# Causal attention on one core: rows normalised by GpSimd before their transposes, output projection in the transposes' banks, product with v in parts

**Profile.** How to read it: one execution, slowest core, us unless ns; L and a number is a source line. 1 busy time by engine, 2 the same in 40 slices (tenths; PEclk the granted TensorE clock), 3 DMA queues, 4 the chain that set the end, 5 groups by cost and what they waited for, 6 DMA issues and landing times. The chain is left out here.

```text
span 6420.6 us, 71259 instructions
## 1 busy us (share of the span) xinstructions
PE 4151.8 (65%) x22532; PEld 1927.3 (30%) x22532; DVE 4477.1 (70%) x7016; ACT 4424.7 (69%) x3439; POOL 1418.0 (22%) x1211
## 2 busy tenths in 40 slices
PE   6888888888888888744454545454544545454446
PEld 4555555555555555521011111110310101111104
DVE  5555555555545555559898898986599898989865
ACT  3444444444444444328999999999289999999992
POOL 0000000000000000004444444442044444444420
PEclk9999999999999999866676677776766777767767
DMA  1000000000000000028888888887288889888871
GB/s 33 5 5 5 5 5 5 4 5 5 5 5 5 5 5 2 3 74 168 186 184 181 184 179 186 186 179 157 102 165 184 182 184 188 176 187 185 181 158 56
DMA packets 137164, 628.41 MB, mean 98 GB/s; under 512 B 28038, under 2 KB 66120, under 8 KB 66632
## 3 DMA queue, kind: packets, MB, share of 16 engines
q0 software_dynamic: 73728, 536.90, 41.7%
q1 hardware_dynamic: 63048, 86.55, 3.9%
HBM read 65.30 MB, written 21.23 MB: 13 GB/s over the span
## 5 line engine op out<-in xcount | busy, mean ns | idle before, releaser
L1244 DVE SCALAR_TENSOR_TENSOR b_tiles<-b_ra_rep,b_cap,psum 128x1024 f32<-128x1024 f32 x1024 | 1260.4, 1270 | 248.4 <-PE psum L1475 235.0
L562 DVE CUSTOM_DVE_ANT_0 a_srow<-psum,a_bias 128x512 f32<-128x512 f32 (+3 forms) x1280 | 729.0, 607 | 554.9 <-PE psum L732 527.2
L1475 PE MATMUL psum<-b_qT,b_kT 126*128 126x512 bf16 x2048 | 766.8, 486 | 499.5 <-DVE b_tiles L1244 496.0
L635 ACT ACTIVATE a_pT<-psum 128x512 f32<-128x512 f32 (+3 forms) x848 | 439.8, 548 | 926.4 <-PE psum L743 924.1
L1488 PE MATMUL psum<-b_tiles,b_v_aug 128*32 128x512 f32 x2464 | 449.4, 814 | 681.2 <-ACT b_tiles L1388 681.1
L1251 DVE TENSOR_SCALAR b_tiles<-b_tiles 128x2048 f32<-128x2048 f32 x512 | 667.1, 1303 | 5.5
L732 PE MATMUL psum<-a_k,a_q 64*128 64x512 f32 (+3 forms) x2560 | 637.2, 576 | 36.1 <-DVE a_cmax L562 22.2
L743 PE MATMUL psum<-ident,a_srow 128*128 128x128 f32 x4352 | 615.9, 280 | 44.2 <-ACT a_pT L635 36.9
L648 ACT ACTIVATE a_srow<-a_srow,a_nmax 128x1536 f32<-128x1536 f32 (+15 forms) x512 | 610.3, 1198 | 33.1 <-DVE a_nmax L568 30.1
L199 POOL MEMSET ffn_rank<- 128x1 f32 x16 | 0.7, 99 | 2701.2 <-POOLq L74 2701.2
L1388 ACT ACTIVATE b_tiles<-b_tiles,b_sc 128x4096 f32<-128x4096 f32 x154 | 585.5, 3802 | 5.1
(11 more groups left out here) (213 smaller groups left out, 5936.7 us busy)
## 6 DMA issues: line engine op xcount, KB each, us to landing
b_tiles<-b_tiles POOLq DMA_DIRECT2D x308, 1024.0 KB, 12.5
X<-b_tiles POOLq DMA_DIRECT2D x204, 1024.0 KB, 13.0
b_ra_rep<-ra_scratch SPq DMA_DIRECT2D x32, 1024.0 KB, 6.6
x_scratch<-X SPq DMA_DIRECT2D x8, 1024.0 KB, 10.5
kv_scratch<-b_tiles SPq DMA_DIRECT2D x4, 2048.0 KB, 8.8
X<-x_scratch SPq DMA_DIRECT2D x8, 1024.0 KB, 9.4
X<-in_x_dram SPq DMA_DIRECT2D x4, 1024.0 KB, 9.7
a_wqk<-in_wqk_dram SPq DMA_DIRECT2D x32, 128.0 KB, 2.6
```

The source lines that it names most:

```text
L562: nc.vector.tensor_tensor_reduce(out=srow[:, n % ROWS, h, a:z], in0=bank(c % 2 * 2 + h, 0, z - a), in1=bias[:, h, off + a:off + z], scale= ...
L1244: nc.vector.scalar_tensor_tensor(out=a[:, s * HALF:(s + 1) * HALF], in0=ra_rep[:, j, s * HALF:(s + 1) * HALF], scalar=cap[:, j, k:k + 1], ...
L1475: last = nc.tensor.matmul(half_ps(s)[:, i * BANK:(i + 1) * BANK], kT[:, j, k * P:(k + 1) * P], qT[:, j, cs], start=True, stop=True)
```

**Timings so far.**

| | before |
|---|---|
| median of 3 runs | 6423.55 us |
| profiled execution | 6422.4 us, span 6420.6 us |
| TensorE matmuls, whole span | 4151.8 us (65%) |
| VectorE, ScalarE, GpSimd, whole span | 4477.1 us (70%), 4424.7 us (69%), 1418.0 us (22%) |
| first attention, 220 to 2700 us (2480 us): TensorE | 2159.16 us busy, granted clock 0.98 |
| the same stretch: VectorE, ScalarE, GpSimd | 1265.99, 1101.29, 0.42 us busy |
| one head pair, 1030 to 1194 us (164 us): TensorE, VectorE, ScalarE | 144.94, 82.96, 72.40 us busy |

**Reference program.**

```python
scale = DH ** -0.5
bias = slope[:, None, None] * (pos[:, None] - pos[None, :])
scores = jnp.einsum('bihd,bjhd->bhij', q, k) * scale + bias[None]
scores = jnp.where(causal[None, None], scores, jnp.float32(-1e+30))
attn = jax.nn.softmax(scores, axis=-1)
out = jnp.einsum('bhij,bjhd->bihd', attn, v).reshape(b, n, H * DH)
return out @ Wo + bo        # added to x
```

**Change tried.** GpSimd multiplies each row of exponentials by 1/z in place, one head of a tile at a time, and the transposes wait for that. VectorE takes the reciprocals one head at a time, the first in the middle of its step and the second at the end. zrep, zT, their identity products and the scaling of oT are gone; ScalarE copies oT out of bank 6. The output projection writes to a bank of the transposes' ring and VectorE adds it to X from there. The product with v comes in parts of four key tiles between the slots of scores, and each eviction to pT waits for the part that has read its place. The transposes alternate between the two heads. VectorE evicts every fourth entry of the ring and the projections, where it evicted every third. The four value blocks are spread over steps 0 and 1, and the first slot of scores waits for two of the four copies of q.

```diff
@@ -384,41 +384,56 @@
     slots = [[(a, min(a + BANK, (it + 1) * P)) for a in range(0, (it + 1) * P, BANK)] for it in tiles]
     slot0 = [sum(len(c) for c in slots[:n]) for n in range(TB + 1)]
     NSL = slot0[TB]
     NVE = 4
-    blocks = [[(h, a, min(a + 4, it + 1)) for h in range(2) for a in range(0, it + 1, 4)] for it in tiles]
-    evac0 = [NVE + sum(len(c) for c in blocks[:n]) for n in range(TB + 1)]
-    NEV = evac0[TB]
+    groups = [[(a, min(a + 4, it + 1)) for a in range(0, it + 1, 4)] for it in tiles]
+    parts = [[(a, min(a + 4, 2 * ib + 2)) for a in range(0, 2 * ib + 2, 4)] for ib in reversed(range(NIB))]
+    part0 = [sum(len(c) for c in parts[:k]) for k in range(NIB + 1)]
+    NPA = part0[NIB]
     ROWS = 3
     LAG = 2
     STEPS = TB + 4
     PROJ = ["q3", "k0", "k1", "k2", "k3", "q2", "q1", "q0"]
     NPR = len(PROJ)
-    on_dve = [e % 3 == 2 for e in range(NEV)]
+    def order(n):
+        m, k = n - LAG, (n - 4) // 2
+        s = [("S", i) for i in range(len(slots[n]))] if n < TB else []
+        t = [("T", i) for i in range(len(groups[m]))] if 0 <= m < TB else []
+        a = [("A", i) for i in range(len(parts[k]))] if n >= 4 and n % 2 == 0 else []
+        seq = []
+        for i in range(max(len(s), len(t), len(a), 1)):
+            seq += s[i:i + 1]
+            if i == 0 and n >= 5 and n % 2:
+                seq += [("O", k)]
+            seq += a[i:i + 1] + t[i:i + 1]
+            if n < 2 and i % 2:
+                seq += [("V", 2 * n + i // 2)]
+        if a:
+            seq += [("C", k)]
+        if n >= TB:
+            seq += [("P", 2 * (n - TB)), ("P", 2 * (n - TB) + 1)]
+        return seq
+    ring = []
+    for n in range(STEPS):
+        for what, i in order(n):
+            ring += {"T": [("T", n - LAG, i, 0), ("T", n - LAG, i, 1)], "V": [("V", i)], "O": [("O", i)]}.get(what, [])
+    NEV = len(ring)
+    place = {entry: e for e, entry in enumerate(ring)}
+    on_dve = [entry[0] == "O" or e % 4 == 3 for e, entry in enumerate(ring)]
+    tile_end = [place["T", n, len(groups[n]) - 1, 1] + 1 for n in range(TB)]
     def count(upto):
         return sum(on_dve[:upto])
     n_dve = count(NEV)
     n_act = NEV - n_dve
-    def order(n):
-        s = [("S", i) for i in range(len(slots[n]))] if n < TB else []
-        t = [("T", i) for i in range(len(blocks[n - LAG]))] if 0 <= n - LAG < TB else []
-        x = []
-        if n == 0:
-            x = [("V", i) for i in range(NVE)]
-        if n >= 4:
-            x = [("O", (n - 5) // 2) if n % 2 else ("A", (n - 4) // 2)]
-        if n >= TB:
-            x += [("P", 2 * (n - TB)), ("P", 2 * (n - TB) + 1)]
-        parts = max(len(s), len(x), 1)
-        seq = []
-        for i in range(parts):
-            seq += s[i:i + 1] + x[i:i + 1] + t[i * len(t) // parts:(i + 1) * len(t) // parts]
-        return seq
     with ExitStack() as ctx:
         def sb(n, shape, dt=F32):
...
-        def evacuate(eng, copy, g, n, i, dve_side):
-            e = i if n is None else evac0[n] + i
+        def bank_free(eng, g, e):
+            if e >= 3:
+                evacuated(eng, g, e - 3)
+            elif e == 0:
+                eng.wait_ge(dve_evac, g * n_dve)
+                eng.wait_ge(act_evac, g * n_act)
+        def copy_values(eng, copy, g, i, dve_side):
+            e = place["V", i]
             if on_dve[e] != dve_side:
                 return
-            eng.wait_ge(probT_done, g * NEV + e + 1)
-            done = dve_evac if dve_side else act_evac
-            src = bank(T_BANKS[e % 3])
-            if n is None:
-                eng.wait_ge(av_done, g * NIB)
-                copy(v_sb[:, 4 * i:4 * i + 4, :], src.rearrange("p (t d) -> p t d", t=4)).then_inc(done, 1)
-                return
-            h, a, z = blocks[n][i]
+            eng.wait_ge(bank_done, g * NEV + e + 1)
+            eng.wait_ge(av_done, g * NPA)
+            copy(v_sb[:, 4 * i:4 * i + 4, :], bank(T_BANKS[e % 3]).rearrange("p (t d) -> p t d", t=4)
+                 ).then_inc(dve_evac if dve_side else act_evac, 1)
+        def copy_weights(eng, copy, g, n, i, dve_side):
+            a, z = groups[n][i]
             il = tiles[n] % 2
-            if n % 2 == 0:
-                eng.wait_ge(av_done, g * NIB + n // 2)
-            copy(pT[:, h, a:z, il * P:(il + 1) * P], src[:, 0:(z - a) * P].rearrange("p (j i) -> p j i", i=P)
-                 ).then_inc(done, 1)
+            for h in range(2):
+                e = place["T", n, i, h]
+                if on_dve[e] != dve_side:
+                    continue
+                eng.wait_ge(bank_done, g * NEV + e + 1)
+                if n >= 2:
+                    k = n // 2 - 1
+                    eng.wait_ge(av_done, g * NPA + (part0[k] + i + 1 if n % 2 == 0 else part0[k + 1]))
+                else:
+                    eng.wait_ge(av_done, g * NPA)
+                copy(pT[:, h, a:z, il * P:(il + 1) * P],
+                     bank(T_BANKS[e % 3], 0, (z - a) * P).rearrange("p (j i) -> p j i", i=P)
+                     ).then_inc(dve_evac if dve_side else act_evac, 1)
         @block.sync
         def _(sp):
...
+            with pool.Fori(0, BATCH * PAIRS) as g:
+                for n in range(TB):
+                    for h in range(2):
+                        pool.wait_ge(zinv_done, (g * TB + n) * 2 + h + 1)
+                        pool.sem_inc(passed, 1)
+                        row = srow[:, n % ROWS, h, 0:(tiles[n] + 1) * P]
+                        nc.gpsimd.tensor_scalar(row, row, zinv[:, n, h:h + 1], 1.0, ALU.mult, ALU.mult
+                                                ).then_inc(scaled, 1)
         @block.vector
         def _(dve):
@@ -545,16 +580,22 @@
             def body(b, hp, last):
                 g = b * PAIRS + hp
-                added = b * TB + TB + g * NIB
                 dve.wait_ge(bias_done, (g + 1) * 2)
+                def invert(m, h):
+                    dve.wait_ge(exp_done, (g * TB + m) * 2 + h + 1)
+                    nc.vector.reciprocal(zinv[:, m, h:h + 1], zsum[:, m, h:h + 1]).then_inc(zinv_done, 1)
                 for n in range(STEPS):
-                    for what, i in order(n):
+                    m = n - 1
+                    seq = order(n)
+                    for j, (what, i) in enumerate(seq):
                         if what == "S":
                             a, z = slots[n][i]
                             c = slot0[n] + i
                             if i == 0:
-                                dve.wait_ge(probT_done, g * NEV + (evac0[n - ROWS + 1] if n >= ROWS else 0))
+                                dve.wait_ge(bank_done, g * NEV + (tile_end[n - ROWS] if n >= ROWS else 0))
                             off = SEQ - P - tiles[n] * P
                             for h in range(2):
                                 dve.wait_ge(scores_done, (g * NSL + c) * 2 + h + 1)
@@ -568,36 +609,25 @@
                                 nc.vector.tensor_reduce(nmax[:, n, :].unsqueeze(2), cmax[:, n, :, 0:i + 1], AX.X, ALU.max,
                                                         negate=True).then_inc(nmax_done, 1)
                         if what == "V":
-                            evacuate(dve, nc.vector.tensor_copy, g, None, i, True)
+                            copy_values(dve, nc.vector.tensor_copy, g, i, True)
                         if what == "T":
-                            evacuate(dve, nc.vector.tensor_copy, g, n - LAG, i, True)
+                            copy_weights(dve, nc.vector.tensor_copy, g, n - LAG, i, True)
+                        if what == "O":
+                            dve.wait_ge(bank_done, g * NEV + place["O", i] + 1)
+                            dve.wait_ge(dve_evac, g * n_dve)
+                            xt = env.X[:, bass.ds(b * TB + tiles[2 * i + 1], 2), :].rearrange("p a d -> p (a d)")
+                            nc.vector.tensor_tensor(xt, bank(T_BANKS[place["O", i] % 3]), xt, ALU.add).then_inc(dve_evac, 1)
...
+                        if 0 <= m < TB and j == (len(seq) - 1) // 2:
+                            invert(m, 0)
                     if 0 <= m < TB:
-                        dve.wait_ge(exp_done, (g * TB + m + 1) * 2)
-                        nc.vector.reciprocal(zinv[:, m, :], zsum[:, m, :]).then_inc(zinv_done, 1)
-                        dve.wait_ge(zinv_done, g * TB + m + 1)
-                        dve.wait_ge(zT_done, g * NIB + max(m // 2 - 1, 0))
-                        nc.vector.tensor_copy(zrep[:, m % 4, :, :], zinv[:, m, :].unsqueeze(2).to_broadcast([P, 2, DH])
-                                              ).then_inc(zrep_done, 1)
+                        invert(m, 1)
                     if n == TB and not last:
                         make_bias(g + 1, hp + 1)
-                    if n >= 4 and n % 2 == 0:
-                        k = (n - 4) // 2
-                        dve.wait_ge(av_done, g * NIB + k + 1)
-                        dve.wait_ge(zT_copied, g * NIB + k + 1)
```

(125 more changed lines are left out.)

**After the run.** New time over old: 0.9599, so faster.

The changed kernel takes 6166.07 us (median of 4 runs, 6154.85 to 6171.99), against 6422.55 us before: 256.5 us less, a ratio of 0.9599 with a 95% interval of 0.9582 to 0.9616. The prediction was 6225 us, with a range of 6140 to 6340 us.

What follows compares the result with a forecast made beforehand. The prediction took TensorE to bound the first attention; 291 us leaving its in-order stream, less 90 us of new waits for GpSimd, gave a net gain of about 200 us and 6225 us, range 6140 to 6340 us.

Steps and rivals of the forecast that it cites:

- That TensorE bounds the stage: First attention, about 220 to 2700 us: TensorE bounds the time, busy for 2159 of 2480 us.
- The identity products: zrep products in TensorE's stream: 0.71 us for each of 128 blocks of queries, so 91 us removed.
- The product in parts: Product with v on TensorE: cutting it into parts moves work without removing any.
- The wait for the addition to X: TensorE's zrep products waiting for the addition to X that frees bank 6: 68.2 us would go.
- The wait of the output projection for oT: TensorE's output projection waiting for the scaled oT: 131.7 us would go.
- The new link through GpSimd: Reciprocal, then GpSimd over the row, before the transposes: 1.9 us at 2048 columns, about 90 us of added waits.
- The other wide rows: Wide rows before the transposes: claimed to wait 0.3 to 1.5 us, above all in two steps without product.
- narrow rows: Narrow rows through GpSimd before the transposes: claimed to fit within TensorE's some 2.4 us of other work.
- The slower case, 3 ns a column: GpSimd beside VectorE: 6.1 us for the widest row, 460 us of waits, about 6590 us; chance of slower 0.07.
- The waits for evictions and scores: TensorE's waits in the first attention: the transposes' eviction waits, 34.6 us, should stay; scores had no term.

**Why the prediction was right in its direction and 59 us short.**

**The main cause.** TensorE sets the time of this stage, its stream is in order, and the change took work and waits out of it. The stage is 251.9 us shorter, 171.0 us of it in TensorE's idle time and 80.9 us in its busy time. Three pieces were put back into the changed kernel (6166.1 us): identity products of the old size cost 89.9 us, the addition to X at the end of VectorE's step (with the projection in bank 6) costs 88.5 us, and the copy of oT at the end of VectorE's step, in place of ScalarE's, costs 46.3 us. Against them stands the new link through GpSimd: without its multiplication the kernel takes 6098.9 us, so it costs 67.2 us. If the effects add up, these come to 157.5 us of the 256.5 us. The other 99 us no run shows by itself; by the waits in the traces they are the rest of the wait for oT and shorter waits for evictions and scores.

**That TensorE bounds the stage** was right. In one head pair its busy and idle time fell by 6.25 and 11.1 us, together the 17.36 us by which the pair became shorter, while ScalarE had more to do than before.

**The identity products** were put at 91 us by 0.71 us for each of 128 blocks; they measured 89.9 us. TensorE's busy time as a whole fell less, by 80.9 us over the stage. The product in parts was held to be neutral, and in one go the kernel took 3.6 us more, within the spread of 17 us.

**The wait for the addition to X**, which had freed bank 6 for the zrep products, was put at 68.2 us, the wait of the trace before. Only its price is in doubt: it went but for 7.7 us, and putting it back, with the projection in bank 6, cost 88.5 us, together with shifts in the waits for evictions and GpSimd. The reason given with it, that bank 6 had to be freed, names only half: with the projection in bank 6 and the addition early in VectorE's step the kernel takes 6170.5 us, as fast as with a bank of its own. The wait belongs to the place where VectorE's program had the addition, behind all evictions of the step. The Trainium skill, "PSUM — Partial Sum Buffer", section "Engine vs sequencer instructions", says that VectorE's queue is strictly first in, first out. The two runs agree, since an addition that was ready early and stood late, once in every second step, cost TensorE 84 us.

**The wait of the output projection for oT** was put at 131.7 us and is 2.3 us now. The size was right: with the first head pair, which the forecast's rows left out, the waits for oT and for the addition were 212.2 us and are 10.0 us now, 202.2 us less against 199.9 us forecast. But the wait for oT has two causes that the prediction did not part. With the copy of oT at the end of VectorE's step, where it stands behind the two passes over the bias once in a pair, the kernel takes 46.3 us more, and not the 100 us and more that were expected of this run. The rest, some 80 us of wait, went with the spread and the multiplication by 1/z; that was read from the traces and not tested alone.

**The new link through GpSimd**, each row multiplied by 1/z before its transposes, was put too high: 90 us against 67.2 us. The duration was right: 1.98 us measured for 2048 columns, 1.9 estimated from an iota. The places were half right. The waits for GpSimd are 72.1 us over the whole stage. Of these, 48.2 us are the second head's row in the two steps without a product, 1.55 and 1.46 us in each pair, as forecast. The other wide rows, which the forecast had waiting as well, wait for nothing. The remaining 23.9 us were not foreseen: narrow rows were said to fit, but the narrowest, of 128 columns, waits 1.38 or 2.49 us in 14 of 16 pairs, because its multiplication runs beside VectorE's passes over the bias (see the last section). The slower case, 3 ns a column, for which the forecast had no row, did not come: it is 0.97 ns a column at 2048 (1.977 us over 2048).

**The waits for evictions and scores** were the step that missed most. The eviction waits were expected to stay, and those of the scores did not enter the forecast. Over the whole stage they fell from 36.9, 3.5, 22.2 and 12.5 us (75.1 us) to 16.9, 11.6 and 6.6 us (35.1 us), 40.0 us less. The 12.5 us were the first scores' wait for the copies of q; it is gone, and the changed kernel waits there for two copies in place of four. Which parts of the new order lower the others was not tried; with the product in one go they do not come back.

**What the sum missed.** The forecast had 110 us less idle time and 91 us less busy time. Over the whole stage the waits fell by 170 us, 60 us more: 40 us in evictions and scores, 18 us in the link, 2 us in the other two waits. Busy time fell by 80.9 us, 10 us less. The forecast also had no term for TensorE's clock, which fell behind the long wait for oT in most pairs of the kernel before: in one pair the projections took 17.2 us there and take 15.1 us now.

**What to carry to other kernels.**

When an in-order engine that sets the time waits for another engine, look first at where that other engine's program has the instruction: here moving an addition of 0.69 us, once in every second step, ahead in VectorE's step was worth 84 us, and the bank that it read was worth nothing measurable. Work on the bounding engine that a nearly idle engine can do is worth its full duration (90 us here), less what the new hand-over costs in the steps that have nothing else to fill it and where another engine holds it up (67 us here). A wait in the trace before is a fair price for its removal, but put it back alone before giving the credit to a part of the change.

**What was not expected of the hardware.**

GpSimd's row of 128 columns takes 0.38 us, or 1.22 us, or 2.33 us, and it is a long one whenever VectorE makes the bias beside it: 1.22 us in ten pairs and 2.33 us in four; the other 18 of the 32 rows of this width take the short time. Three head pairs of the changed kernel, the end of the pair in each (start us, us, engine, line):

```profile
628.60 2.58 DVE L578 TENSOR_SCALAR a_bias<-a_ahead,a_slope 128x2048 f32<-128x2048 f32 x2
628.88 1.22 POOL L567 TENSOR_SCALAR a_srow<-a_srow,a_zinv 128x128 f32<-128x128 f32 x1 [3.24 <-DVE a_zinv L587]
...
630.23 0.33 PE L778 MATMUL psum<-ident,a_srow 128*128 128x128 f32 x1 [1.38 <-POOL a_srow L567]
...
1648.23 2.46 DVE L578 TENSOR_SCALAR a_bias<-a_ahead,a_slope 128x2048 f32<-128x2048 f32 x2
1648.52 2.33 POOL L567 TENSOR_SCALAR a_srow<-a_srow,a_zinv 128x128 f32<-128x128 f32 x1 [3.24 <-DVE a_zinv L587]
...
1650.98 0.33 PE L778 MATMUL psum<-ident,a_srow 128*128 128x128 f32 x1 [2.49 <-POOL a_srow L567]
1651.15 5.29 PE L735 MATMUL psum<-a_xnT,a_wqk 128*128 128x512 f32 x8
...
2230.26 0.33 PE L778 MATMUL psum<-ident,a_srow 128*128 128x128 f32 x1 [2.49 <-POOL a_srow L567]
2230.43 3.60 PE L735 MATMUL psum<-a_xnT,a_wqk 128*128 128x512 f32 x8
```

In the first, GpSimd ends at 630.10 us, just behind the first of two passes of about 1.3 us; in the second it ends at 1650.85 us, just behind both, which end at 1650.69 us. A pass over 2048 columns takes 1.32 us on average (1.28 us before the change), which is faster than VectorE's two-input operation of the same size, 2.31 us. The Trainium skill, "SBUF — State Buffer", section "Who interferes with whom", says that a VectorE instruction in a two-port mode and GpSimd exclude one another for the whole instruction, and that `tensor_scalar` can run in such a mode. The trace agrees with the exclusion, with 1.22 and 2.33 us in place of 0.38. That the passes run in such a mode is inferred from their speed, and no run took the bias away from beside GpSimd. The masked maximum (608 ns) and the exponential (1195 ns) show nothing of the kind.

The wait of 2.49 us has a second price in three of the four pairs that have it. The granted clock in the 5 us from 1650 us is 0.66, a mean of its two levels of 1.2 and 2.4 GHz, and the eight projection matmuls that follow take 5.29 us, where the same eight take 3.60 us in every pair whose wait was 1.38 us. But in the fourth pair, behind the same wait of 2.49 us, the clock stays at 1.00 and they take 3.60 us (at 2230 us, above). Before the change the wait of 3.72 us for oT in the same place was followed by a lower clock in 11 of 14 pairs, between 0.50 and 0.84 over 3 us, and by 1.00 in three. Windows of both kinds, after and before (the clock is the last figure but two of a line):

```profile
1650.00:1655.00 5.00, 4.02 (x7) 1.73 (x8) 1.75 (x3) 0.28 (x1) 0.85 (x1) 0.66 0.00 0
2229.50:2234.50 5.00, 4.24 (x15) 1.91 (x17) 2.20 (x4) 0.28 (x1) 0.63 (x1) 1.00 0.00 0
...
1011.00:1014.00 3.00, 3.00 (x6) 1.29 (x6) 0.00 (x0) 0.00 (x0) 0.00 (x0) 0.62 0.00 0
1171.30:1174.30 3.00, 3.00 (x10) 1.49 (x9) 0.69 (x1) 0.28 (x1) 0.00 (x0) 1.00 0.00 0
```

What decides between the two is not shown here.
